# Redrawing the four order tables of a two-slot decoder kernel, with TensorE's half clock counted

## The chip, the cores and the metric

The kernel runs on one core of one Trainium2 chip. The metric is the device time of one execution in microseconds. Three runs of the kernel before gave 498.56, 496.92 and 498.24 us, so its median is 498.24 us.

The core has five engines with instruction queues of their own: PE (TensorE, matmuls and transposes), DVE (VectorE), ACT (ScalarE), POOL (GpSimd) and SP (SyncE, which only issues DMAs here). An engine executes its queue strictly in the order in which it was written. Engines wait for one another by semaphores.

## The reference, cut to what matters

Two decoder layers on an input of 4 x 512 x 256, with a layer norm behind each of six sublayers:

```
x = _layernorm(x + _L0_attn_ref(...))    # projection, 3-tap conv, gate, long conv, gate, projection
x = _layernorm(x + _L0_xattn_ref(...))   # projection of x plus the mean of the context
x = _layernorm(x + _L0_ffn_ref(...))     # ternary weights, 8-bit activations, 3-tap conv, silu
x = _layernorm(x + _L1_attn_ref(...))    # gated projection, 4-tap conv, silu, projection
x = _layernorm(x + _L1_xattn_ref(...))   # 16-head attention to 64 context rows
x = _layernorm(x + _L1_ffn_ref(...))     # fft, sparse complex weights, inverse fft: one 256x256 matrix
```

The four batch items are independent. Some things are computed once for all of them ahead of their use: the long conv's Toeplitz strip, the ternary weights, the keys and values of the context, the matrix of the last sublayer.

## The kernel before

Two batch items are in flight at any time, one in each of two slots. Slot 0 computes items 0 and 2, slot 1 items 1 and 3. Each slot has its own SBUF buffers and four PSUM banks. The one-time work is a program named `prepare`; it belongs to slot 1 and runs ahead of item 1. So slot 0 starts item 0 at once, and slot 1 starts with `prepare`.

Each engine has, for each slot, a Python generator that issues the instructions of one small step and then yields: one PSUM bank filled, one bank read, one convolution tap, one half of a layer norm. PE has 366 steps over both slots, ACT 345, DVE 542, POOL 192. `merged` (L335) weaves the two generators of an engine into its one queue by a string of zeros and ones in `MERGE` (L101 on): each digit issues the next step of slot 0 or of slot 1. Within a slot the order of steps is fixed; the strings only decide how the two slots' steps alternate. They are the whole subject of this change.

In the text below a step is written with its item (item 0, item 1 and so on) or as prepare's. The steps that matter:

- At the start. PE makes the filter of the long conv in three small products (L445, L449, L453). ACT copies the result to DRAM order and issues at L800 the DMA that spreads it into a strip (`toep_rev`, in the tile colmax). DVE reverses the strip at L1140 (prepare's step *toep*), waiting first for that DMA. DVE adds the identity at L1144 (step *xw1*), sums absolute weights at L1148 and L1152 (*wsum1*, *wsum2*), and sums the context at L1157 (*csum*), for which PE waits at L479 (*part2*).
- DVE splits three bias rows at L1127 to L1132 (*rows1*), and POOL spreads them by three DMAs at L976; the same again for four more rows (*rows0*). PE needs rows0 in the first instruction of *e* (L597).
- Item 0's first sublayer: PE projects (L636, *u*); ACT moves the banks (L883); POOL and DVE convolve (L1023, L1305, *tap*); DVE multiplies at L1310 (*v1.0*, *v1.1*); PE transposes (L657) and multiplies by the strip (L667, *y*).
- A layer norm: DVE statistics L1238, variance L1247; POOL `rstd` L999; DVE `shift` L1231; ACT L843 and POOL L1006 apply it; PE transposes the result (L583).
- The ffn: PE *g* (L693), ACT L908 and L913, DVE *ga*, *gb* (L1351, L1355), DVE `colmax` L1360, DVE amax of tokens (L1369), POOL diag L1064, PE L708, ACT copy L916 (together: the token scale), DVE *hm*, *hq* (L1383, L1386), PE *f* (L617), DVE L1393 (*sum3*).
- prepare's *fA*, *fB* (L534), *fM* (L545) on PE make the last sublayer's matrix; ACT copies fA and fB at L823, DVE reads fM at L1213.

Of the kernel before, what the change touches and what calls it, by code (L numbers as in the profile page):

```python
# [99 lines left out]

MERGE = {  # L101
    "pe":
        "101010001011010100011110111111010001100100110111010100011111111100111100000010011010110000000001"
        "010011111100110000100100011111110100111100000101110110011011101011000111111000111110011110011100"
        "000011110000110011101000111101010001011100101011111011100100010000011111011100000100010111000111"
        "11101001100001011110010101001111101000001101000101100100101011011110111000101111",
    "act":
        "010101000010001011111000000110000110011011001101010000010011111011111111110100000101111001001000"
        "000100000001010011111001111111111100001110101010111011001110110111001110011000010010001100011111"
        "011001110011000001011010001001101001001011011111011111111000000010001001011100100011101111101010"  # L110
        "01001110110110011010100110011000011001110110110001111001011",
    "dve":
        "000100000011111001110010011101010000100110010000000000010100110000111101101101110100101011011010"
        "101101110111111101000100010001001010100100101011111011110000100010100011101010010010110111111111"
        "100010001101111110011110011111111000001111001101111111011100000001011010000011111010110000001001"
        "111010001100000000111110100101000001010101001111110101000011011101111101010011000101101101011011"
        "011011011101100100000010101001001011011111111111100100000001000000010001110111111111111100101000"
        "1111010101001110100000011011101100010000101111111010000011111101",
    "pool":
        "000000110000110000000111111111110101110100000000010001000001111010001111111111111111110000001110"  # L120
        "100000110100101111000000001111111111000110011101001000111000100110001101001111011111000011110011"
        "01",
}


# [1358 lines left out]
```

How the kernel before makes its waits and increments, by code:

```python
            def wait(self, name, n):  # L301
                self.eng.wait_ge(ready[name][self.s], self.r * PER_BATCH[name] + n)
# [1 line left out]
            def full(self, name):  # L305
                self.eng.wait_ge(bank_full[self.s][TURN[name][0]], full_value(self.r, name))
                return self.psum(name)
# [1 line left out]
            def read(self, name):  # L310
                self.eng.wait_ge(bank_read[self.s][TURN[name][0]], full_value(self.r, name))
# [14 lines left out]
        def wait_job_read(eng, name):  # L327
            eng.wait_ge(job_read[READER[name]], JOB[name][1] + 1)
# [31 lines left out]
        @block.sync  # L361
# [35 lines left out]
                load("c1", ac[:, :, TAPS1], column(cb1))  # L397
                load("W_out", W_out_sb[:], chunks(W_out))
                for src, dst in ((chunks(Wk), wk_sb), (chunks(Wv), wv_sb), (column(bk), bk_sb[:]),
                                 (bv.partition_broadcast(P), bvb), (head_mask, mask_sb[:])):
                    load("kv", dst, src)
                for src, dst in ((chunks(Wq), wq_sb[:]), (column(bq), bq_sb[:]), (chunks(Wo), wo_sb[:])):
                    load("attn", dst, src)
                load("dft", dft_sb[2], chunks(dft[2 * D:3 * D]))
                load("dft", wf_nat[0], chunks(wfr))
                load("dft", wf_nat[1], chunks(wfi))
                sp.wait_ge(job_done, JOB["w2T"][0] + 1)
                load("dft", dft_sb[0], chunks(dft[0:D]))
                load("dft", dft_sb[1], chunks(dft[D:2 * D]))
                wait_job_read(sp, "part2")
# [703 lines left out]
            def need(s, n):  # L1114
                vec.wait_ge(vec_step[s], n)
```

## Time and profile before

| | |
|---|---|
| median of three runs | 498.24 us (496.92 to 498.56) |
| the profiled execution | 498.1 us, of which the span of the profile is 496.3 us |
| PE busy | 398.7 us, 80% of the span, 2064 matmuls |
| PE weight loads | 315.5 us |
| DVE busy | 373.9 us, 75%, 758 instructions |
| ACT busy | 220.6 us, 44%, 378 instructions |
| POOL busy | 199.4 us, 40%, 226 instructions |
| granted clock of PE, mean | 0.909 |

Busy time is counted from the span's start. The granted clock is a share of full speed: 1.00 is 2.4 GHz and 0.5 is 1.2 GHz; a mean between the two says what share of a stretch was spent at either. In the chain that ended last, 55% of the span is PE, 29% DVE, 6% POOL, 4% ACT and 1% DMA. Only 4% of the span is DMA work of note: the weights are read within the first 40 us.

### The profile page before, as it was taken

To read this page: it belongs to the slowest core of one execution; us is meant where nothing else is said; L and a number is where in the kernel's file an instruction comes from. 1 tells how busy PE (TensorE), PEld (TensorE's weight loads), DVE (VectorE), ACT (ScalarE), POOL (GpSimd) and SP (SyncE) were. 2 spreads that over 40 slices of the span, in tenths; PEclk is the share of its full clock that TensorE was granted. 3 is DMA by queue.
4 is the path that set the end of the run, shared out by engine and by line. 5 is a ranking of instruction groups with operands and counts; after the bars stand their busy time and mean duration, and the time that the engine had idled before them with its cause. 6 is when DMAs were issued, how large, how long until landed. Compare 5 with 4: busy or idle time off the path is not lost.

```text
span 496.3 us, 6039 instructions
## 1 busy us (share of the span) xinstructions
PE 398.7 (80%) x2064; PEld 315.5 (64%) x2064; DVE 373.9 (75%) x758; ACT 220.6 (44%) x378; POOL 199.4 (40%) x226
## 2 busy tenths in 40 slices
PE   2859998565697689999998979764354999899995
PEld 1638886454485468778786857553233888677883
DVE  2698779979899874865766778899989658656663
ACT  4413355332473155655445352835301454455434
POOL 4531625136157735410117284310728688300032
PEclk9979998975988889999999998957766999999999
DMA  5991100010000000000010100000000000000002
GB/s 147 241 314 57 44 1 0 2 42 1 1 0 0 1 0 1 1 2 1 0 44 1 44 1 1 0 1 1 0 1 0 1 0 1 1 0 1 1 2 85
DMA packets 17374, 12.92 MB, mean 26 GB/s; under 512 B 6759, under 2 KB 16320, under 8 KB 17344
## 3 DMA queue, kind: packets, MB, share of 16 engines
q1 hardware_dynamic: 16880, 12.32, 8.1%
q10 hardware_dynamic: 144, 0.20, 0.6%
q8 instruction: 17, 0.28, 0.2%
q14 instruction: 13, 0.11, 0.1%
q0 software_dynamic: 320, 0.02, 0.0%
HBM read 10.23 MB, written 2.10 MB: 25 GB/s over the span
## 4 chain that ended last, share of the span: by engine, by line
PE 55%; DVE 29%; POOL 6%; ACT 4%; issue 3%; DMA 1%; SPq 0%; POOLq 0%; ACTq 0%; DVEq 0%
PE bank L636 9%; PE bank L601 7%; PE bank L617 6%; PE bank L745 5%; PE bank L763 5%; PE bank L583 4%; DVE colmax L1360 4%; PE bank L693 4%; PE bank L667 3%; PE bank L753 3%; PE bank L734 3%; DVE stats L1238 3%; DVE pad L1351 2%; DVE pad L1355 2%; DVE arena L1386 2%
## 5 line engine op out<-in xcount | busy, mean ns | idle before, releaser
L999 POOL TENSOR_TENSOR rstd<-vareps,halfneg 128x2 f32<-128x2 f32 x48 | 34.4, 717 | 175.3 <-DVE vareps L1247 174.9
L583 PE MATMUL bank<-eye_sb,xn 128*128 128x128 f32 x128 | 22.1, 304 | 20.0 <-POOL xn L1006 19.9
L1425 DVE TENSOR_REDUCE smax<-bank 128x8 f32<-128x512 f32 x32 | 22.0, 688 | 20.5 <-PE bank L745 20.3
L843 ACT ACTIVATE xn<-res,shift,rstd 128x256 f32<-128x256 f32 x32 | 19.1, 596 | 35.0 <-DVE shift L1231 34.9
L583 PEld LDWEIGHTS bank<-eye_sb,xn 128*128 128x128 f32 x128 | 17.1, 159 | 27.4 <-issue 26.0
L745 PE MATMUL bank<-kbd,arena 128*128 128x512 f32 x64 | 33.9, 617 | 0.1
L763 PEld LDWEIGHTS bank<-vbd,arena 128*128 128x128 f32 x256 | 31.4, 192 | 3.0 <-issue 2.1
L1412 DVE SCALAR_TENSOR_TENSOR arena<-pad,acs,arena 128x512 f32<-128x512 f32 x32 | 27.7, 873 | 7.2 <-POOL arena L1084 6.7
L908 ACT ACTIVATE pad<-bank,fc,fcs 128x512 f32<-128x512 f32 x32 | 24.5, 770 | 15.9 <-PE bank L693 15.7
L763 PE MATMUL bank<-vbd,arena 128*128 128x34 f32 x256 | 31.1, 269 | 0.0
L617 PE MATMUL bank<-W_out_sb,arena 128*128 128x256 f32 x128 | 30.7, 391 | 0.2 <-ACT arena L936 0.2
L1360 DVE TENSOR_REDUCE colmax<-arena 128x512 f32<-128x2048 f32 x8 | 29.7, 3717 | 0.9 <-ACT arena L913 0.8
L617 PE MATMUL bank<-w2q,arena 128*128 128x256 bf16 x128 | 22.6, 343 | 9.2 <-DVE arena L1386 9.2
L913 ACT ACTIVATE arena<-pad 128x512 f32<-128x512 f32 x32 | 20.1, 628 | 22.1 <-DVE pad L1355 22.1
L1006 POOL TENSOR_SCALAR xn<-res,rstd,shift 128x256 f32<-128x256 f32 x32 | 20.9, 654 | 20.2 <-DVE shift L1231 20.2
L952 ACT ACTIVATE arena<-arena 128x512 f32<-128x512 f32 x32 | 20.0, 628 | 20.4 <-DVE arena L1430 20.3
L617 PEld LDWEIGHTS bank<-W_out_sb,arena 128*128 128x128 f32 x128 | 24.6, 197 | 5.0 <-ACT arena L936 1.1
L693 PE MATMUL bank<-xhi,w1q 128*128 128x512 f32 (+1 forms) x72 | 27.4, 469 | 0.3 <-DVE pad L1355 0.3
L693 PE MATMUL bank<-xlo,w1q 128*128 128x512 f32 (+1 forms) x72 | 25.0, 434 | 3.0 <-DVE xlo L1285 3.0
L1305 DVE SCALAR_TENSOR_TENSOR arena<-pad,uc,arena 128x512 f32<-128x512 f32 x24 | 21.6, 930 | 7.4 <-POOL arena L1023 6.2
L1351 DVE SCALAR_TENSOR_TENSOR pad<-bank,fcs,pad 128x511 f32<-128x511 f32 x32 | 23.7, 741 | 4.0 <-ACT pad L908 4.0
L1023 POOL TENSOR_SCALAR arena<-pad,uc 128x512 f32<-128x512 f32 x16 | 18.6, 1163 | 17.5 <-ACT pad L883 17.4
(188 smaller groups left out, 1090.4 us busy)
## 6 DMA issues: line engine op xcount, KB each, us to landing
xin<-in_x_dram SPq DMA_DIRECT2D x4, 512.0 KB, 4.1
arena<-in_L_ffn_w_dram SPq DMA_DIRECT2D x2, 1024.0 KB, 9.0
out_dram<-arena SPq DMA_DIRECT2D x8, 256.0 KB, 2.1
pad<-in_L_attn_W_in_dram SPq DMA_DIRECT2D x2, 512.0 KB, 6.1
arena<-in_L_attn_w_in_dram SPq DMA_DIRECT2D x2, 256.0 KB, 4.9
arena<-in_L_xattn_W_dram SPq DMA_DIRECT2D x1, 512.0 KB, 4.0
W_out_sb<-in_L_attn_W_out_dram SPq DMA_DIRECT2D x1, 512.0 KB, 5.6
arena<-in_dft_dram SPq DMA_DIRECT2D x2, 256.0 KB, 5.6
```

The lines of the kernel that those rows point to most:

```text
L583: last = pe.transpose(p[:, k * D + t * P:k * D + (t + 1) * P], src[:, 2 * h + t, k * P:(k + 1) * P], ident)
L601: last = pe.matmul(o, lhs[:, k, tt * P:(tt + 1) * P], weights[:, k, :], start=False, stop=k == KD - 1)
L617: last = pe.matmul(p[tt // 2][:, tt % 2 * D:(tt % 2 + 1) * D], lhs[:, k, tt * P:(tt + 1) * P], weights[:, k, :], start=row is None and k = ...
L636: last = pe.matmul(p[:, cols], w[k], buf[:, k, cols], start=n + k + h == 0, stop=n + k == 3 and cols.stop == S, skip_group_check=True)
L693: last = pe.matmul(p[:, cols], w1q[:, k, m * P:(m + 1) * P], buf[:, k, cols], start=part + k == 0, stop=part + k == 2)
L745: fill(f"s.{i}", pe.matmul(p[:], qT[s][:, g, t * P:(t + 1) * P], kbd[s][:, g, :], start=True, stop=True))
L763: last = pe.matmul(p[:, j * 2 * VW:(j + 1) * 2 * VW], pT[s][:, n % 2, c * P:(c + 1) * P], vbd[:, b, j, :], start=True, stop=True)
L908: done(act.activation(gconv[s][:, m % 4, :], p[:], ACT.Identity, bias=fc[:, m, TAPS_F:TAPS_F + 1], scale=fcs[:, m, 1:2]), "gmid", s)
L999: done(pool.tensor_tensor(rstd[s][:, 2 * h:2 * h + 2], vareps[s][:, 2 * h:2 * h + 2], halfneg[:, 0:2], ALU.pow), "rstd", s)
L1351: n = st(vec.scalar_tensor_tensor(c[:, 1:S], g[:, 0:S - 1], fcs[:, m, 0:1], c[:, 1:S], ALU.mult, ALU.add))
L1360: n = st(vec.tensor_reduce(colmax[s][:, m // 4, :], hid[s][:, m - 3:m + 1, :].rearrange("p m t -> p t m"), AX, ALU.max, apply_absolute_val ...
L1412: ins = vec.scalar_tensor_tensor(c, pad[s][:, j, 1 + tap:1 + tap + S], acs[:, j, tap:tap + 1], c, ALU.mult, ALU.add)
```

## The change

The four strings of `MERGE` are replaced by four others of the same lengths and with the same numbers of zeros and ones. Nothing else in the program changes: each engine issues the same steps, and each slot issues them in the same order. What differs is where the steps of one slot stand among those of the other: 126 of PE's 366 steps change their place in the queue (by 4 places at most), 155 of ACT's 345 (by up to 7), 212 of DVE's 542 (by up to 6), 63 of POOL's 192 (by up to 10).

```diff
 MERGE = {
     "pe":
-        "101010001011010100011110111111010001100100110111010100011111111100111100000010011010110000000001"
-        "010011111100110000100100011111110100111100000101110110011011101011000111111000111110011110011100"
-        "000011110000110011101000111101010001011100101011111011100100010000011111011100000100010111000111"
-        "11101001100001011110010101001111101000001101000101100100101011011110111000101111",
+        "101010010101101000011110111111101000110011010110100100011111111100111000010010011110100000000001"
+        "010011101111100000101000011111111101001100000101110110011001111011000111111000111101000111101101"
+        "000011110000101011110000111110100000101110010111111011001000010001101111011100000010100111000111"
+        "11101001100001011110100110001111101000100111000010100011010011011110111000111110",
     "act":
-        "010101000010001011111000000110000110011011001101010000010011111011111111110100000101111001001000"
-        "000100000001010011111001111111111100001110101010111011001110110111001110011000010010001100011111"
-        "011001110011000001011010001001101001001011011111011111111000000010001001011100100011101111101010"
-        "01001110110110011010100110011000011001110110110001111001011",
+        "101001000100010011110001001010011010101101100000101001001100111011111111110100010011110101000000"
+        "000100000010011001111011111110111100001111001011011011001101111011000110101001010000101010011111"
+        "111000110101000001011000100010110010010101111111011111111000000001000101110100011001110111110011"
+        "00001111100101011001101011010000010111010110110001111001101",
     "dve":
-        "000100000011111001110010011101010000100110010000000000010100110000111101101101110100101011011010"
-        "101101110111111101000100010001001010100100101011111011110000100010100011101010010010110111111111"
-        "100010001101111110011110011111111000001111001101111111011100000001011010000011111010110000001001"
-        "111010001100000000111110100101000001010101001111110101000011011101111101010011000101101101011011"
-        "011011011101100100000010101001001011011111111111100100000001000000010001110111111111111100101000"
-        "1111010101001110100000011011101100010000101111111010000011111101",
+        "100011000011010001110010011101010010001100000001000000110011000101110110010101110100111111100100"
+        "001101110111111101000100010001001010100100101011111111100100000011000011101000001110111011111111"
+        "100100001101111111011100011111111000001111001111011111011100000000111000000101101111110000001001"
+        "111010001100000001011111001100000101010100101011111001000010101110111110101010100010110110111010"
+        "101101101101001010000100000101110111011111111111010010000000001000010001110111111111111100101000"
+        "1111001100110110010001100011101100010000101111111100000001111111",
     "pool":
-        "000000110000110000000111111111110101110100000000010001000001111010001111111111111111110000001110"
-        "100000110100101111000000001111111111000110011101001000111000100110001101001111011111000011110011"
-        "01",
+        "100000000001100100000101111111111101110100000000100010000001111000101111111111111111110000001110"
+        "001000110100110111000000111110101111010100010101010100110100100110001101001101111111000011110011"
+        "10",
 }
```

Read as steps, the differences that the prediction speaks of are these.

- DVE, the first 17 steps. Before: w_in_lo, xlo1.0, xlo1.1 of item 0, rows1, then item 0's taps u0, u2, u0, u2 and v1.0, tap u1, then prepare's toep, xw1, wsum1, wsum2, csum, then tap u3, v1.1. After: rows1, w_in_lo, xlo1.0, xlo1.1, **toep, xw1**, the four taps, wsum1, wsum2, v1.0, csum, tap u1, tap u3, v1.1.
- ACT, the first steps: filt1 of prepare ahead of item 0's w_in_hi (L874), filt2 ahead of xhi.
- PE at the start: prepare's w1T, w2T, part2 and abssum each one place ahead of a step of item 0.
- POOL: rows1 first of all; rows0 from ahead of item 0's first layer norm (step 7) to behind it (step 11).
- PE, steps 30 to 42: prepare's v.1, fA and fM ahead of item 0's x2.0, x2.1 and x3; item 1's x1 ahead of item 0's first g. DVE: fM ahead of xlo3. Then item 1's taps and first layer norm ahead of some of item 0's ga and gb.
- Second round (items 2 and 3), DVE, steps 353 to 417: both of item 2's colmax sweeps, and its hm, hq and sum3 steps, further ahead of item 3's g steps and hm, hq. PE: item 2's f.k1 to f.k4 ahead of item 3's amax transpose instead of behind it.

## Rows read from the trace of the kernel before

**Rows 1.** The page's slices of 12.4 us: DVE's busy tenths and PE's granted clock.
```profile
DVE  2698779979899874865766778899989658656663
...
PEclk9979998975988889999999998957766999999999
```

**Rows 2.** Stretches (us): busy time of each engine (instructions), granted clock, DMA.
```profile
34.00:66.00 32.00, 32.00 (x174) 27.37 (x173) 25.42 (x66) 10.66 (x18) 13.13 (x15) 1.00 0.24 75
66.00:99.00 33.00, 25.42 (x123) 20.16 (x122) 29.61 (x45) 16.11 (x26) 10.13 (x9) 0.95 0.00 1
...
186.00:250.00 64.00, 63.19 (x376) 50.91 (x375) 40.10 (x82) 36.51 (x65) 16.96 (x18) 1.00 0.00 1
...
345.00:388.00 43.00, 21.68 (x116) 16.91 (x115) 37.37 (x64) 9.76 (x17) 23.99 (x24) 0.69 0.00 0
388.00:496.00 108.00, 100.19 (x558) 80.58 (x557) 69.67 (x166) 54.34 (x99) 39.62 (x43) 0.99 0.03 11
```

**Rows 3.** The chain that ended last, in order of time: start, us, what.
```profile
19.21 2.45 DVE arena L1305 x3
...
25.27 2.19 DVE wsum L1148
...
33.65 4.28 PE bank L667 x16
```

**Rows 4.** Timeline of the start: start, us, engine, line, out<-in [idle before <-releaser].
```profile
12.25 0.69 DVE L1285 TENSOR_TENSOR xlo<-bank,xhi 128x512 fp32r<-128x512 f32 x1 [0.83 <-ACT xhi L865]
...
12.86 0.27 DVE L1127 CAST kbd<-colmax 3x256 bf16<-3x256 f32 x1
13.03 0.55 ACTq L800 DMA_DIRECT2D colmax<-hrow  x1
...
17.29 0.75 DVE L1305 SCALAR_TENSOR_TENSOR arena<-pad,uc,arena 128x512 f32<-128x512 f32 x1 [2.64 <-POOL arena L1023]
...
23.91 0.77 DVE L1140 COPY toep<-colmax 128x384 f32<-128x384 f32 x1
24.60 0.67 DVE L1144 TENSOR_TENSOR xw<-bank,eye_sb 128x512 f32<-128x512 f32 x1
...
25.20 2.27 DVE L1148 TENSOR_REDUCE wsum<-arena 128x1 f32<-128x2048 f32 x1
...
30.51 1.87 PE L479 MATMUL bank<-xin,res 128*4 128x256 f32 x4 [6.37 <-DVE res L1159]
...
31.15 0.69 DVE L1310 TENSOR_TENSOR arena<-arena 128x512 f32<-128x512 f32 x1
```

**Rows 5.** DMA issues: tile, queue, count, KB each, median us from issue to landing.
```profile
colmax<-hrow ACTq DMA_DIRECT2D x1, 192.0 KB, 9.3
...
rows<-kbd POOLq DMA_DIRECT2D x3, 2.0 KB, 4.5
...
colmax<-in_L_attn_b_out_dram POOLq DMA_DIRECT2D x1, 1.0 KB, 2.7
```

**Rows 6.** Timeline from 34 to 63 us: POOL's row DMAs, their reader, and fB's copy.
```profile
34.96 2.39 POOL L976 DMA_DIRECT2D rows<-kbd  x3 [7.61 <-DVE kbd L1132]
...
49.90 0.55 POOL L1006 TENSOR_SCALAR xn<-res,rstd,shift 128x256 f32<-128x256 f32 x1 [0.37 <-DVE shift L1231]
...
51.30 0.27 PE L597 MATMUL bank<-rows,ones_b 128*128 128x256 bf16 x1
...
62.30 0.60 ACT L823 ACTIVATE arena<-bank 128x512 f32<-128x512 f32 x1 [2.18 <-PE bank L534]
```

**Rows 7.** Timeline at 106 us: DVE waits for item 1's second layer norm.
```profile
105.90 0.76 DVE L1238 BATCH_NORM_STATS2 stats<-bank 128x6 f32<-128x256 f32 x2 [1.78 <-PE bank L601]
```

**Rows 8.** Timeline of the second round's ffn, 365 to 386 us.
```profile
366.29 0.69 DVE L1369 TENSOR_REDUCE amax<-bank 128x4 f32<-128x512 f32 x1 [0.60 <-PE bank L701]
...
371.92 1.79 DVE L1383 TENSOR_TENSOR arena<-arena,colmax 128x512 f32<-128x512 f32 x1 [1.43 <-ACT colmax L916]
...
379.90 1.09 PE L583 MATMUL bank<-eye_sb,xn 128*128 128x128 f32 x4 [6.97 <-POOL xn L1006]
```

## The prediction, made before the changed kernel ran

> **What bounds the kernel now.** I read the slices of the page first, then the busy time by stretch, then the chain of waits, and last the timeline where the new order differs. The slices show DVE at eight tenths or more over most of 25 to 180 us, and PE's clock at full speed except in separate dips [rows 1]. By stretch, two engines take turns. From 34 to 66 us PE is busy for all 32.00 us, and from 186 to 250 us for 63.19 of 64.00: there PE is the bound, at a granted clock of 1.00. From 66 to 99 us DVE is busy 29.61 of 33.00 us, and from 345 to 388 us 37.37 of 43.00, while PE idles half of the time at a mean clock of 0.69: there DVE is the bound, and PE, cold behind pauses, only lengthens the waits. The last 108 us are PE's again, 100.19 us busy at 0.99 [rows 2]. So the half clock stands where PE is mostly not the bound, which limits what an order that counts it can win. The start is a chain too: it runs through DVE's taps, the sums of weights and the long convolution on PE [rows 3].
>
> The change moves no work between engines. Its whole effect is which stall appears and which goes, so I walk the moved steps and ask of each whether its input is there at its new place.
>
> **Part 1, the start: DVE waits for the strip.** Today DVE ends xlo1.1 at 12.25 + 0.69 = 12.94 us, splits the bias rows until about 14.7, and starts the first tap at 17.29. The strip's DMA is issued at 13.03 and takes 9.3 us to land, so it is there at 22.3; toep starts at 23.91 and never waits [rows 4, 5]. In the new order toep stands in front of the first tap. DVE, with rows1 and xlo done at about 13.3, then stands until 22.3, and with it all that is queued behind: the taps, v1.0, both weight sums and csum. From 22.3 it has to do toep 0.77, xw1 0.67, four taps at 0.75 (3.00), two sums at 2.27 (4.54), v1.0 0.69, csum about 0.84 (an entry of the size of a tap, 0.75, bounds it as well), two more taps 1.50, v1.1 0.69 [rows 4]. That is 12.7 us; consecutive rows overlap by some 0.06 us each, so about 12.1, and v1.1 ends near 34.5 us. Today it ends at 31.15 + 0.69 = 31.84. That is +2.7 us. Part of today's later work is already inflated by POOL (three taps of the chain take 2.45 us in place of 2.25 [rows 3]), which is why the delay isn't the full stall.
>
> PE's next work, part2, waits for csum and so starts about 2.2 us later than 30.51, behind a longer pause. Today it runs for 1.87 us [rows 4] and the strip product behind it, 4.28 us, at full clock [rows 3]. With the pause longer, the change back to full clock comes later, and the first microsecond or two of that product run at half speed: I add 0.8. Together +3.5 us at the end of the long convolution. Bounds: +2.0, if the strip lands a microsecond sooner and nothing runs cold; +5.0, if half of the product does. Nothing absorbs it: from 34 to 66 us PE has no idle time [rows 2].
>
> The other moves of the start cost nothing. ACT serves filt1 before w_in_hi, so w_in_lo and xlo come later, but PE's third product reads xlo only some 2 us after it begins u.0; xlo1.1 moves from 12.94 to about 13.3, with about 0.8 us of cover left. If that cover is gone, PE is late by as much, one for one.
>
> The Trainium skill, DMA: Bandwidth & Descriptors, section Anatomy of one DMA, gives a fixed 2.0 us and bytes over 436 GB/s, which for this strip is 2.5 us, an estimate from the page. By that rule the strip would land at 15.5, before the first tap, and this part would cost nothing. The same page's section Issuing engines are not separate DMA queues says that all issuers share the 16 DMA engines. The measured 9.3 us decides for the second.
>
> **Part 2, 48 to 66 us: rows0 and fM.** POOL issues rows0's three DMAs at 34.96 today, takes 2.39 us for it, and they land 4.5 us later in the median; the reader starts at 51.30, far behind. In the new order they are issued behind item 0's xn, which ends at 49.90 + 0.55 = 50.45 [rows 6]. The last lands between 50.45 + 1.9 + 2.7 = 55.1 and 50.45 + 1.9 + 4.5 = 56.9 us (in today's time; 2.7 us is the landing of a small POOL load on a quiet queue [rows 5], 1.9 the part of 2.39 before the third issue ends). PE meanwhile does fA, moved ahead of e: its reader is due at about 51.3 + 3.5 = 54.8. So PE waits 0.3 to 2.1 us, the whole PE queue behind it; I take 0.8. fM now follows fB directly and needs ACT's copy of fB, 0.60 us [rows 6], where two transposes stood between: +0.7 on PE.
>
> **Part 3, 66 to 106 us: item 1 goes first.** Because x3 stands behind fM and item 1's x1 ahead of g, item 0's ga and gb start later, and DVE, the bound here, loses about 1.4 us by 85 us (fM's 0.7 included). In return item 1's layer norm no longer stands behind three of item 0's conv steps of about 0.75 each, and that removes DVE's wait of 1.78 us at 105.90 [rows 7]. Net -0.4 us; bounds -1.0 and +1.4 (nothing returned).
>
> **Part 4, second round, 320 to 388 us.** DVE is the bound. The new order sends item 2's token scale and its hm, hq ahead of item 3's g steps, so PE can do f.k1 to f.k4 before item 3's amax, and DVE has hq steps to do while PE transposes amax: the 0.60 us wait goes. Item 2's sum3 and statistics then stand ahead of item 3's hm.0 and fill most of its 1.43 us wait: -0.9. Item 2's shift comes before item 3's hq steps and not between them, which takes about 0.8 us off the wait of 6.97 us that PE has for x4 at 379.90 [rows 8]. Sum -2.3 us; bounds 0 (DVE's total is what it is, and a new wait of the same size appears) and -3.5. From 388 us PE is the bound, so what is won here stays won.
>
> **Elsewhere**, from 186 to 320 us and behind 388, swaps are between steps that both wait for PE: each gives one slot what it takes from the other, and PE's sum stays. I count them at nothing; the cover is PE's full queue, and where it has a hole a swap costs or wins one step, 0.6 to 1.9 us.
>
> **Sum.** +3.5 + 0.8 - 0.4 - 2.3 = +1.6 us on the profiled execution's 498.1 us, which is 0.14 us under the median of the runs: 499.7 us. fM's wait is within part 3.
>
> **The rivals.**
> 1. *The start costs nothing.* The strip's DMA lands early, or the start has slack that I don't see. If it lands as fast as the quiet 2.7 us [rows 5], at 15.7, the term of +3.5 goes: 496.2 us, faster. Against it is that the bulk of the weights moves in these same microseconds, and moves by the same places in both kernels. It decides if the landing comes before about 18 us.
> 2. *Slower outright.* rows0 lands late (+2.1), the second round gives nothing back (0 for -2.3), the start as computed: 498.1 + 3.5 + 2.1 - 0.4 = 503.3 us. The mechanism is one: the new order trusts DMAs to land at once, puts an in-order engine behind each, and the delay goes into a PE that has no idle time up to 66 us. It decides from about 2 us of PE wait at e.
> 3. *The half clock is avoided.* If the order keeps PE from pausing, cold stretches go. A slice of 12.4 us that reads 8 tenths (0.80 to 0.90) has spent about 2 x 0.15 x 12.4 = 3.7 us at the half clock [rows 1], which costs 1.9 us where PE is the bound; two such fewer than today give 498.1 + 1.6 - 3.8 = 495.9 us. For it: the mean clock of 0.69 from 345 to 388 us. Against: PE is idle there because of DVE [rows 2].
>
> The Trainium skill, TensorE: Matmul & The Clock Gate, Part 1, says that the clock is throttled by default and that activity releases it. By that rule the longer pause at the start speaks against this change; the row of part2 alone doesn't show how much.
>
> **How the numbers follow.** My sum, 0.45, give or take 1.5 us: it lies across the bound of 0.3% (1.5 us, about what a measurement of this kernel can tell from no change), half slower and half same. Rival 1 0.17, rival 3 0.15 (both faster), rival 2 0.23 (slower). That gives faster 0.32, same 0.22, slower 0.46. The range holds rivals 1 to 3 nearly to their centres: 495.5 to 503.8 us; the likeliest case's own is 498.2 to 501.2.
>
> **What would show it.** Right: DVE idle from 13 to 22 us in front of L1140, released by the strip's DMA; v1.1 ending near 34.5; PE waiting for rows at L597 near 58 us; no wait of DVE in front of item 1's second layer norm; x4 of item 2 earlier against the end than today. Wrong: the first tap before 18 us; a toep step that doesn't wait; a start that ends where it does now. The sum is wrong also if swaps counted at nothing, some 400 of them, add up.

## The result and the profile after

The changed kernel takes 494.44 us (median of six runs, 492.68 to 495.02) against 497.69 us for the kernel before on the same chip: a ratio of 0.9925, 95% interval 0.9897 to 0.9953, so about 3.7 us less (3.3 by the medians). The forecast was 499.7 us, slower: it has the wrong sign, and the time lies 1.1 us under its range. The profiled execution has a span of 492.7 us against 496.3.

The slices of the page of the kernel after, and the stretches of [rows 2] in it (columns as there):

```profile
DVE  3298388999899795685657677899998758657664
...
PEclk9959989977789889999999999977758999999999
```

```profile
34.00:66.00 32.00, 31.01 (x162) 26.16 (x161) 21.46 (x51) 9.32 (x14) 10.12 (x11) 0.95 0.23 74
66.00:99.00 33.00, 29.61 (x142) 23.57 (x142) 29.50 (x48) 16.43 (x27) 11.83 (x12) 0.95 0.00 1
186.00:250.00 64.00, 62.63 (x360) 49.17 (x359) 41.92 (x89) 37.62 (x65) 19.80 (x21) 1.00 0.00 1
345.00:388.00 43.00, 25.71 (x133) 18.62 (x132) 40.50 (x75) 11.50 (x19) 23.86 (x26) 0.77 0.00 0
```

Against [rows 1], DVE is down from 6 to 2 tenths in the second slice, from 12.4 us on, and from 7 to 3 in the fifth; PE's clock in the third fell from 7 to 5. The last stretch is the other way round: DVE is busy 40.50 of 43.00 us where it was 37.37 [rows 2], and PE 25.71 for 21.68. The start got worse and the second round's ffn better.

Following one step after another in both traces gives the running account (after minus before, same step): +2.7 us behind the start, +5.5 at 94 us, +3.6 at 116 us and, but for swapped steps, up to 245 us, +2.8 at 272 us, +2.2 at 312 us, and then -3.3 at 388 us and -3.6 at the end. So 5.5 us of gain are made between 312 and 388 us, and the early part loses nearly what I had said. Two single traces carry an error of their own: in the twelve runs below that leave the order of the start as it was, the same step at 49 us lies between 1.5 us earlier and 0.6 us later than in the trace of the kernel before.

**The start went as forecast.** The chain of waits of the kernel after, and DVE's timeline at the start:

```profile
11.73 0.38 ACT hrow L797
12.14 9.53 DMA colmax<-hrow
21.87 0.89 issue
22.76 0.68 DVE xw L1144
23.44 2.65 DVE arena L1305 x4
26.09 2.19 DVE wsum L1148
...
36.02 4.58 PE bank L667 x16
```

```profile
21.69 1.15 DVE L1140 COPY toep<-colmax 128x384 f32<-128x384 f32 x1 [9.46 <-DMA colmax<-hrow]
...
31.93 1.87 PE L479 MATMUL bank<-xin,res 128*4 128x256 f32 x4 [8.85 <-DVE res L1159]
...
33.23 0.69 DVE L1310 TENSOR_TENSOR arena<-arena 128x512 f32<-128x512 f32 x1
```

DVE stands 9.46 us for the strip's DMA, which now is part of the chain; v1.1 ends at 33.92 (forecast 34.5, before 31.84); the strip product takes 4.58 us where it took 4.28 [rows 3].

**48 to 68 us did not.** The timeline of the kernel after, PE's reader of rows0, and what held fM:

```profile
57.52 0.27 PE L597 MATMUL bank<-rows,ones_b 128*128 128x256 bf16 x1
...
63.60 2.35 POOL L981 TENSOR_TENSOR W_in_lo<-pad,W_in_top 128x1024 fp32r<-128x1024 f32 x1
63.67 2.30 DVE L1231 SCALAR_TENSOR_TENSOR shift<-mv,rstd 128x2 f32<-128x2 f32 x1 [0.81 <-POOL rstd L999]
66.06 1.02 ACT L855 ACTIVATE xn<-bank,shift,rstd 128x256 f32<-128x256 f32 x2 [2.02 <-DVE shift L1231]
66.97 0.59 ACT L823 ACTIVATE arena<-bank 128x512 f32<-128x512 f32 x1
...
67.62 1.74 PE L545 MATMUL bank<-arena 128*128 128x256 f32 x4 [2.59 <-ACT arena L823]
```

PE comes to L597 without a wait. But fM waits 2.59 us for fB's copy, not 0.7: ACT has to do item 0's normalization (L855) first, that waits for DVE's shift, and this tiny step (two elements per partition) lasts 2.30 us and ends 0.02 us behind POOL's 128x1024 split (L981), which began 0.07 us before it. The step of the same item in the kernel before took 0.16 us.

**The second round's ffn.** DVE's and PE's rows of the kernel after that answer to [rows 8]:

```profile
351.36 0.90 DVE L1383 TENSOR_TENSOR arena<-arena,colmax 128x512 f32<-128x512 f32 x1
352.84 0.60 DVE L1386 TENSOR_SCALAR arena<-arena 128x512 bf16<-128x512 f32 x1
...
368.91 0.88 DVE L1393 SCALAR_TENSOR_TENSOR res<-bank,amax,xn 128x256 f32<-128x256 f32 x2 [0.31 <-PE bank L617]
...
375.42 1.09 PE L583 MATMUL bank<-eye_sb,xn 128*128 128x128 f32 x4 [0.60 <-POOL xn L1006]
...
383.80 0.88 DVE L1393 SCALAR_TENSOR_TENSOR res<-bank,amax,xn 128x256 f32<-128x256 f32 x2 [0.49 <-PE bank L617]
```

and the same instructions in the kernel before, with two waits that I had not listed:

```profile
334.49 0.75 DVE L1351 SCALAR_TENSOR_TENSOR pad<-bank,fcs,pad 128x511 f32<-128x511 f32 x1 [0.94 <-ACT pad L908]
335.61 0.75 DVE L1351 SCALAR_TENSOR_TENSOR pad<-bank,fcs,pad 128x511 f32<-128x511 f32 x1 [0.37 <-ACT pad L908]
351.26 1.79 DVE L1383 TENSOR_TENSOR arena<-arena,colmax 128x512 f32<-128x512 f32 x1
354.29 1.17 DVE L1386 TENSOR_SCALAR arena<-arena 128x512 bf16<-128x512 f32 x1
387.09 0.88 DVE L1393 SCALAR_TENSOR_TENSOR res<-bank,amax,xn 128x256 f32<-128x256 f32 x2 [3.05 <-PE bank L617]
```

DVE's steps 348 to 418, the same 71 in both kernels, are the cleanest account. From the end of the step ahead of them they take 62.13 us before and 56.60 after. Of the 5.53 us, 3.36 are idle time ahead of these steps that is gone (3.95 to 0.59), and 2.17 are instructions that got shorter, because POOL runs beside others of them: item 2's hm.0 took 1.79 and takes 0.90, its hq.0 1.17 and 0.60, item 3's hm.0 1.79 and 1.07, against one hq that grew from 0.42 to 1.51. POOL's rows beside item 2's hm.0, before and after:

```profile
351.24 2.94 POOL L1069 TENSOR_TENSOR arena<-arena,colmax 128x512 f32<-128x512 f32 x2 [2.84 <-ACT colmax L916]
```

```profile
350.44 1.27 POOL L1069 TENSOR_TENSOR arena<-arena,colmax 128x512 f32<-128x512 f32 x1 [0.25 <-ACT colmax L916]
```

Before, POOL's first instruction (1.26 us) starts together with hm.0 and so holds it for nearly its whole length; after, it starts 0.92 us ahead of it. Three forms of instruction are stretched in these 71 steps, in both traces, and each long one overlaps a POOL instruction that had begun first and ends a fixed time behind it: L1383 0.54 to 0.55 us, L1386 0.28 to 0.29 us, L1231 0.02 us.

### The profile page after: what moved, and what is told of

Same layout as the page of the kernel before. It is cut to its first block, busy times and chain, and to the rows that moved or that the text cites. A ratio compares the mean times of both kernels' runs of the same rounds, so it can differ in the third digit from the quotient of the medians.

```text
span 492.7 us, 6038 instructions
## 1 busy us (share of the span) xinstructions
PE 399.2 (81%) x2064; PEld 313.3 (64%) x2064; DVE 370.9 (75%) x758; ACT 220.5 (45%) x377; POOL 195.9 (40%) x226
## 4 chain that ended last, share of the span: by engine, by line
PE 41%; DVE 35%; POOL 9%; issue 6%; ACT 5%; DMA 2%; SPq 1%; POOLq 0%; ACTq 0%; DVEq 0%
PE bank L601 5%; DVE colmax L1360 5%; PE bank L745 5%; PE bank L763 5%; PE bank L617 5%; DVE stats L1238 4%; PE bank L636 4%; DVE pad L1355 3%; PE bank L583 3%; DVE pad L1351 3%; PE bank L753 3%; DVE arena L1386 3%; PE bank L667 2%; POOL xn L1006 2%; DMA colmax<-hrow 2%
## 5 line engine op out<-in xcount | busy, mean ns | idle before, releaser
L617 PE MATMUL bank<-w2q,arena 128*128 128x256 bf16 x128 | 23.0, 339 | 19.5 <-DVE arena L1386 19.5
L617 PE MATMUL bank<-W_out_sb,arena 128*128 128x256 f32 x128 | 31.0, 392 | 2.9 <-ACT arena L936 2.9
L617 PEld LDWEIGHTS bank<-w2q,arena 128*128 128x128 bf16 x128 | 14.4, 121 | 27.2 <-DVE arena L1386 15.1
L1006 POOL TENSOR_SCALAR xn<-res,rstd,shift 128x256 f32<-128x256 f32 x32 | 22.6, 707 | 21.7 <-DVE shift L1231 21.7
L617 PEld LDWEIGHTS bank<-W_out_sb,arena 128*128 128x128 f32 x128 | 24.5, 197 | 7.9 <-issue 3.5
L693 PE MATMUL bank<-xhi,w1q 128*128 128x512 f32 (+1 forms) x72 | 25.5, 440 | 3.9 <-DVE pad L1355 3.9
L693 PE MATMUL bank<-xlo,w1q 128*128 128x512 f32 (+1 forms) x72 | 23.6, 412 | 3.3 <-DVE xlo L1285 3.3
L1238 DVE BATCH_NORM_STATS2 stats<-res 128x6 f32<-128x256 f32 x64 | 24.0, 417 | 0.9
```

The source lines that it names most:

```text
L617: last = pe.matmul(p[tt // 2][:, tt % 2 * D:(tt % 2 + 1) * D], lhs[:, k, tt * P:(tt + 1) * P], weights[:, k, :], start=row is None and k = ...
L693: last = pe.matmul(p[:, cols], w1q[:, k, m * P:(m + 1) * P], buf[:, k, cols], start=part + k == 0, stop=part + k == 2)
L1006: done(pool.tensor_scalar(xn[s][:, t, :], res[s][:, t, :], rstd[s][:, t:t + 1], shift[s][:, t:t + 1], ALU.mult, ALU.add), "xn_even", s)
L1238: k = st(vec.bn_stats(stats[s][:, t, :], tile(t)))
```

## The experiments

The edits are all to the strings of `MERGE`. A group below is a run of neighbouring steps of one engine behind which both orders have issued the same steps; so each group can be taken from either kernel. Its place is the time of its first step in the kernel before. Lists of steps give the slot's program in front of the colon (P for prepare, 0 to 3 for the item) and T. for a transpose. Each comparison is with the kernel before on the same chip; 0.001 is 0.5 us. In the first four kernels every line behind `MERGE` has a number lower by one.

**Which part of the change does what.** The start undone in the changed kernel, as DVE's first steps (PE's, ACT's and the other POOL steps of the first 36 us go back as well):

```diff
-P:rows1 0:w_in_lo 0:xlo1.0 0:xlo1.1 P:toep P:xw1 0:taps P:wsum1 P:wsum2 0:v1.0
+0:w_in_lo 0:xlo1.0 0:xlo1.1 P:rows1 0:taps 0:v1.0 0:tap P:toep P:xw1 P:wsum1 P:wsum2
```

> The changed kernel with the order of its first 36 us put back as before (all four engines; rows0 stays late). Theory A (the start costs what its wait for the strip costs): in the changed trace the end of the long convolution's first output lies 2.7 us later than before, so this runs 2.7 us under the changed kernel's 494.4, 491.7 us, against the kernel before -6 us. Rival B (the start's delay is absorbed later on, by waits that would have come anyway): 494.4 us, no difference. Rival C (the later clock phases turn over with any shift of the start): anywhere between 490 and 497, and then the gain of the ffn stretch at 345 to 388 us is changed as well.

Measured 0.9894 (0.9877 to 0.9912), 491.85 us. By the ratios that is 1.5 us under the changed kernel, where the forecast was 2.7, and the two intervals overlap: this run alone doesn't tell theory A from a smaller cost. The strip's place alone, in the kernel before:

```diff
     "dve":
-        "000100000011111001110010011101010000100110010000000000010100110000111101101101110100101011011010"
+        "000110000001111001110010011101010000100110010000000000010100110000111101101101110100101011011010"
```

> The kernel before with one step of one engine moved: DVE reverses the strip (L1140) ahead of the first tap, not behind the sixth step. Theory A: DVE stands from about 14.7 to 22.3 us for the strip's DMA and the whole kernel is 2.5 to 3.5 us slower, 500.5 us. Rival B (slack in the start): 497.7 us, same. Rival (the strip lands sooner if asked sooner): the wait ends before 18 us.

Measured 1.0071 (1.0055 to 1.0087), 3.5 us more: the forecast of part 1, with its size. The timeline of this kernel shows the wait alone:

```profile
21.78 1.11 DVE L1139 COPY toep<-colmax 128x384 f32<-128x384 f32 x1 [7.90 <-DMA colmax<-hrow]
```

The second ffn alone, in the kernel before (shown: PE's groups; ACT 7, DVE 16 and POOL 3 go with them):

```diff
-3:T.x2.0 2:g.3 | 3:T.x2.1 3:e 2:g.4 | 3:T.x3.0 2:g.6 | 3:T.x3.1 2:g.7 | 3:g.7 2:scale 2:f.k0
+2:g.3 3:T.x2.0 | 2:g.4 3:T.x2.1 3:e | 2:g.6 3:T.x3.0 | 2:g.7 3:T.x3.1 | 2:scale 2:f.k0 3:g.7
-3:amax 2:f.k1 2:f.k2 2:f.k3 3:scale 2:f.k4 2:f.k5 .. | 2:T.x4.0 3:f.k0
+2:f.k1 2:f.k2 2:f.k3 2:f.k4 3:amax 2:f.k5 .. 3:scale | 3:f.k0 2:T.x4.0
```

> The kernel before with only the moved steps of the second round's ffn stretch (312 to 388 us of the trace before), all four engines. Theory A (this stretch is where the gain is, and its size was underrated): -6.2 us, 491.5 us. My forecast's term was -2.3 us, 495.4 us. Rival C (the gain needs the other changes, whose shift moves PE's clock phases): under -2 us.

Measured 0.9883 (0.9864 to 0.9901), 5.8 us less. And the changed kernel with that stretch put back:

> The changed kernel with the second round's ffn stretch put back as before. Theory A: all that is left are the start's cost and small swaps, so 494.4 + 6.2 = 500.6 us, slower than the kernel before by 2.9 us. Rival (the gain is spread over all the swaps): near 497, between the two kernels.

Measured 1.0088 (1.0071 to 1.0105): without this stretch the change is a loss of 4.4 us, where I expected 2.9. These two settle which term was wrong.

**Where in the ffn the gain is, and whose it is.** The stretch in two, at 345 us:

> The kernel before with only the moved steps whose place in it lies between 312 and 345 us (PE 4 groups, ACT 7, DVE 10, no POOL). Theory A, the gain of the second ffn is two gains that add up, about 2.1 us won ahead of 345 us and 3.5 us behind it: 494.6 us against 496.8. Theory B, only the whole stretch gives it, since an order won early is lost again at DVE's waits for the token scales: no change, 496.8.

> The kernel before with only the moved steps between 345 and 388 us (PE 3 groups, DVE 6, POOL 3). Theory A, two gains that add up: 3.5 us less, 493.3, with DVE's wait at L1386 for the last x4 transpose gone and PE's wait for it shorter. Theory B, this stretch gains only what my prediction gave the whole, 2.3: 494.5. Theory C, the part ahead of it is what makes item 2's inputs come early enough: less than 1 us, 496.

Measured 0.9934 (0.9913 to 0.9956) and 0.9946 (0.9929 to 0.9963): 3.3 and 2.7 us, which add up to the 5.8 within their errors. Theory A holds, with the first half larger and the second smaller than I had them. In the first, DVE's idle time over the 71 steps falls by 1.53 us (the waits of 0.94 and 0.37 us go), in the second by 1.47.

DVE's order alone:

> The kernel before with only DVE's moved steps between 312 and 388 us; PE, ACT and POOL keep the old order. Theory A, the gain is DVE's: DVE is the bound there, and its own order does most of it: 4 to 5.5 us less, 492 to 493. Theory B, DVE is held by POOL's order (the shared work of rstd, shift and the token scale) and by PE's: 1 to 2 us less or a loss, 495 or more.

Measured 1.0066 (1.0049 to 1.0084): 3.3 us more. DVE is the bound there, and yet its better order loses when the others keep theirs. Its new waits (DVE's timeline of this kernel, then PE's):

```profile
321.10 3.62 DVE L1360 TENSOR_REDUCE colmax<-arena 128x512 f32<-128x2048 f32 x1 [1.92 <-ACT arena L913]
334.75 1.41 DVE L1351 SCALAR_TENSOR_TENSOR pad<-bank,fcs,pad 128x511 f32<-128x511 f32 x2 [1.00 <-ACT pad L908]
339.36 3.62 DVE L1360 TENSOR_REDUCE colmax<-arena 128x512 f32<-128x2048 f32 x1 [1.23 <-ACT arena L913]
...
375.66 0.88 DVE L1393 SCALAR_TENSOR_TENSOR res<-bank,amax,xn 128x256 f32<-128x256 f32 x2 [4.34 <-PE bank L617]
```

```profile
368.60 1.08 PE L701 MATMUL bank<-eye_sb,colmax 128*128 128x128 f32 x4 [12.20 <-DVE colmax L1365]
```

PE has item 3's amax transpose ahead of item 2's f.k1, as before, while DVE now does item 3's colmax behind item 2's hq. So PE stands 12.20 us, f.k1 to f.k7 behind it, and DVE pays 4.34 us at sum3. The reverse, PE's and ACT's moves up to 345 us without DVE's:

> Only PE's and ACT's moves of 312 to 345 us, with DVE in the old order. Theory A, the orders gain only where they agree, as DVE's alone lost 3 us: no gain or a loss, 1.000 to 1.003. Theory B, PE's order is what gains (item 2's g earlier), and DVE follows for itself: 1.5 to 3 us less (0.995).

Measured 1.0069 (1.0057 to 1.0081): a loss of 3.4 us, more than I expected. DVE's moves without the others' lose, and so do PE's and ACT's without DVE's, while up to 345 us all three engines together win 3.3 (the two kernels that lose are not exact halves of one: DVE's goes on to 388 us). And all but POOL's three groups:

> The moves of 312 to 388 us on PE, ACT and DVE, with POOL in the old order. Theory A, the gain is one of dependences, DVE fed in the order in which PE and ACT now deliver; POOL's three groups matter only where DVE waits for rstd: 1 to 2 us less gain, so 492 to 493 against 496.8 (0.991). Theory B, much of it is that POOL's order keeps its large steps out of DVE's (the hm.0 steps at half their length): the gain is mostly gone, 495 (0.997).

Measured 0.9905 (0.9892 to 0.9918): 4.7 us less, theory A. POOL's order would be worth about 1.1 us, but the interval overlaps that of the whole stretch (0.9864 to 0.9901), so the times alone don't show it. The traces do: over the 71 steps DVE's instructions lost 0.87 us where in the second ffn alone they lost 2.28. POOL's order sets beside which instructions of DVE it runs.

**The stretch of rows0 and fM.** The moves that start between 36 and 76 us:

> The kernel before with only the moved steps between 36 and 76 us: rows0 late on POOL, and fM, x2 and x3 reordered on PE, DVE and ACT. Theory A: rows0 costs nothing, and the wait of fM for the copy of fB (2.6 us in the changed kernel) is mostly made up for by 100 us, since DVE bounds that stretch: 0.5 to 1.5 us more, 497.8. Theory B: the wait passes through whole, 2.6 us more, 499.4. Theory C: nothing, 496.8.

Measured 1.0052 (1.0034 to 1.007): 2.6 us more, theory B. The text above says too much of this kernel: POOL's group with rows0 begins at 35.0 us and stayed where it was, so the run shows fM's place and what goes with it. It has the same picture as the changed kernel:

```profile
59.30 2.34 POOL L981 TENSOR_TENSOR W_in_lo<-pad,W_in_top 128x1024 fp32r<-128x1024 f32 x1
59.37 2.29 DVE L1231 SCALAR_TENSOR_TENSOR shift<-mv,rstd 128x2 f32<-128x2 f32 x1 [0.81 <-POOL rstd L999]
...
63.31 2.07 PE L545 MATMUL bank<-arena 128*128 128x256 f32 x4 [2.58 <-ACT arena L823]
```

rows0 by itself, in the kernel before:

```diff
     "pool":
-        "000000110000110000000111111111110101110100000000010001000001111010001111111111111111110000001110"
+        "000000100001110000000111111111110101110100000000010001000001111010001111111111111111110000001110"
```

> The kernel before with only POOL's rows0 DMAs moved behind item 0's first layer norm. In the changed kernel fA stands ahead of e and covers their landing. Theory A: without fA ahead, PE stands at L597 for them, 2 us and more, and as PE is the bound up to 66 us it shows in the end: 1.5 to 2.5 us more (1.004). Theory B: the wait is there but DVE, bound from 66 us, absorbs it: 1.000. Theory C: they land in time even so, no wait.

Measured 1.0099 (1.0072 to 1.0127): 4.9 us more from three 2 KB DMAs, twice what I expected and more than the strip's 3.5 us. PE's timeline of this kernel:

```profile
54.32 0.27 PE L597 MATMUL bank<-rows,ones_b 128*128 128x256 bf16 x1 [3.00 <-issue]
54.43 1.05 PE L601 MATMUL bank<-xw,xT 128*128 128x256 f32 x4
55.29 0.40 PE L597 MATMUL bank<-rows,ones_b 128*128 128x256 bf16 x1
55.49 1.91 PE L601 MATMUL bank<-xw,xT 128*128 128x256 f32 x4
57.19 0.42 PE L597 MATMUL bank<-rows,ones_b 128*128 128x256 bf16 x1
57.41 1.68 PE L601 MATMUL bank<-xw,xT 128*128 128x256 f32 x4
```

PE stands 3.00 us. The timeline names no releaser, but the third DMA is issued at 51.3 us and all three land 2.9 to 3.0 us behind their issue, the last so at 54.2 to 54.3, just ahead of PE's start. Behind the pause its clock is at the lower level for a while (0.80 in the mean from 51.3 to 60 us, where the kernel before has 1.00), and the same product takes 1.91 us for 1.03. The shift is 3.0 us at the first of e, 4.7 behind fB, and 4.2 to the end. In the changed kernel rows0 is just as late; there the cover is fA. Undone there:

> The changed kernel with only rows0 put back to its early place on POOL. Theory A, fA in front of e covers rows0: no difference from the changed kernel, 0.9925 of the time before. Theory B, its late issue costs something by another way (POOL's queue, W_in_lo behind it): 1 us less, 0.990.

Measured 0.9938 (0.9923 to 0.9952), which can't be told from the changed kernel's 0.9925: no difference. In the changed kernel the last of the three DMAs is issued at 54.6 us and they land 2.8 to 3.1 us after their issue, so at 57.4 to 57.7; PE comes at 57.52, with 0.2 us of waiting on its queue. So the cover by fA holds to within a few tenths of a microsecond.

**The rest.**

> The kernel before with all moved steps of the first 36 us on all engines, rows0 left early. Theory A, the start's loss is the wait for the strip, and the other moves there do nothing: 3.6 us more, as with the strip alone (1.007). Theory B, the moves of PE and ACT there give back half: 1.5 to 2 us more (1.0035), which is what the start costs inside the changed kernel.

Measured 1.0067 (1.0053 to 1.008), theory A: the whole start costs what the strip's place costs.

> The kernel before with only the moved steps between 76 and 240 us (PE 7 groups, ACT 14, DVE 10, POOL 3). Theory A: these moves are what gives back part of the start's and of fM's loss in the changed kernel, and they gain 1 to 2 us alone as well: about 0.997 of the time before. Theory B: they only give back what was lost ahead of them, since they let item 1 in while item 0 is late; alone they change nothing, 1.000.

> The kernel before with only the moved steps between 240 and 300 us. The shift of the changed kernel falls by 0.9 us there. Theory A: 0.9 us less, 0.998. Theory B: PE bounds that stretch, and the 0.9 is given back: 1.000, as my prediction had it (elsewhere 0).

Measured 0.9983 (0.9963 to 1.0002) and 0.9981 (0.9962 to 1.0): some 0.9 us each, neither told apart from nothing for certain.

> The changed kernel with all that lies ahead of 76 us put back (the strip, rows0, fM, x2, x3, the first g and item 1's u). If the stretches add up (second ffn -5.7, 240 to 300 -0.9, 76 to 240 -1, behind 388 us 0), it is the fastest of all, 489 to 490 against 496.8 (0.985). Rival: what is put back only moves losses behind 76 us, and it stands with the two best so far, 491 (0.988).

Measured 0.9841 (0.9812 to 0.987), 489.36 us, span 488.1: the fastest of all, 7.9 us under the kernel before. The terms add up within their errors (-5.8, -0.9 and -0.9 give -7.6). It is the changed kernel without the late strip, the late rows0 and the early fM.

## Why the prediction was wrong

**Part 1 (+3.5)** was right in mechanism and size: 3.5 us with the strip alone, 3.3 with the whole start. DVE waits, v1.1 is 2.1 us later, part2 1.4, PE is colder behind (the strip product ends 2.7 us later), and nothing absorbs it before 66 us. In the five traces with the late strip that end lies 1.5 to 3.2 us behind the kernel before. What I quoted from the Trainium skill, DMA: Bandwidth & Descriptors, section Anatomy of one DMA, is a fit for DMAs that POOL issues, and this one is ACT's; the two traces have it at 9.3 and 9.5 us with the DMA engines 0.98 to 0.99 busy from 12 to 36 us.

**Part 2 (+0.8 for rows0)** was wrong, and by luck without harm. What failed in it is the landing: I had the third issue at 1.9 us behind xn's end and 2.7 to 4.5 us on top; the third issue begins 1.1 us behind the first, and the landing takes 2.8 to 3.1. In the time of the kernel before, that is 54.3 to 54.6 us, ahead of e's 54.8. I also had wrong the price if the cover fails: I gave 2.1 us at most, and alone it is 4.9, because PE pays again at half clock. My rival 2 had the right mechanism at less than half its price.

**fM (+0.7)** was mis-sized: the wait is 2.6 us. I looked at the copy's own 0.60 us and not at what stands ahead of it in ACT's queue, nor at POOL's step beside DVE's shift. The stretch costs 2.6 us alone. **Part 3 (-0.4)** was to come out of it: 1.9 us are given back between 94 and 116 us in the changed kernel (+5.5 to +3.6), DVE's wait at L1238 [rows 7] is gone, and so the sum at 116 us, +3.6, was close to my +3.9, from terms of other sizes.

**Part 4 (-2.3)** is the step that failed and turned the sign: the stretch measures -5.8 alone. Two things were left out of it. (1) I named the stretch from 320 us on, but listed three waits that all lie behind 365; the waits of 0.94 and 0.37 us at 334 us fall too, and the half ahead of 345 us alone is worth 3.3 us. (2) Durations: I took DVE's work as fixed ("DVE's total is what it is"), but 2.2 of its 58.2 us were instructions held up beside POOL's, which another order avoids. Behind those steps little is added: the wait at item 3's sum3 fell from 3.05 to 0.49 us, but one of 1.15 us for POOL at L1386 is new, and other steps came closer to those of POOL. Even my bound of -3.5 lay short.

**Elsewhere (0)** has -0.9 from 240 to 300 us, and the stretch from 76 to 240 us, which overlaps part 3, another -0.9; neither can be told apart from nothing for certain. The last sentence of the prediction warned of it.

The sum from single runs is +3.3 +2.6 -0.9 -0.9 -5.8 = -1.7 us; measured are -3.7 (and -3.1 with rows0 undone, which is the same kernel in effect). The 1.5 to 2 us between them lie with the start: on top of the kernel with the start undone (0.9894) it costs 1.5 to 2.2 us, where alone it costs 3.3 to 3.5, though the intervals are nearly as wide as the difference. The traces of these two kernels, the same but for the start, show where the cost is given back. The steps of the changed kernel lie 4.0 us later at 35 us and up to 176, 2.7 us later from 180 us, and 1.9 us later from 375 us to the end. At both drops PE runs products of *f* behind a pause, and less of them at the lower clock level. At the first it is item 1's, in the kernel with the start undone (where L616 is L617) and in the changed one:

```profile
175.36 4.30 PE L616 MATMUL bank<-w2q,arena 128*128 128x256 bf16 x20
```

```profile
179.41 2.95 PE L617 MATMUL bank<-w2q,arena 128*128 128x256 bf16 x20
```

The granted clock over them is 0.54 and 0.79. The kernel with rows0 undone has the same drops (4.5, 3.3 and 2.6 us later than with the start undone). So rival C of the first experiment holds in part: a shifted start changes which products behind it run cold. These are single traces, and why the clock is back sooner there stays open.

Rivals 1 and 3 had the right sign for the wrong reasons. The start did cost. As to the half clock, the mean grant rose from 0.909 to 0.915, but the second ffn alone won its 5.8 us at 0.912, in a stretch where the busy engine is DVE (59.97 us of the 62.5 from 317.5 us, with PE at 35.43), and DVE's own 71 steps account for 5.3 of them: 3.0 us of waits and 2.3 of shorter instructions. So most of the gain of this stretch isn't the half clock. Up to 2 us that are given back behind the late start are, but they only lessen a loss.

## What to carry to other kernels

Where two streams share in-order engines, judge a reordering over the whole stretch in which the busiest engine runs both, and sum its idle time and its durations there; three waits picked from a timeline gave 2.3 us where the stretch held 5.8. An order is one object over all engines: DVE's moves alone lost 3.3 us, PE's and ACT's up to 345 us alone lost 3.4, up to 345 us the three together won 3.3, and the whole stretch on all engines won 5.8. A small DMA moved late in a stretch where TensorE is the bound costs its landing and then the cold clock behind it (4.9 us for three of 2 KB), unless a long product stands in front of its reader.

## What the runs showed of the hardware

- A DVE instruction of two elements per partition (L1231) took 2.30 and 2.29 us in two kernels, each time ending 0.02 us behind a 128x1024 instruction of POOL that had begun 0.07 us before it. In the changed kernel 40 of its 48 instances take 0.14 to 0.16 us, and the other seven 0.30 to 1.22. The Trainium skill, SBUF — State Buffer, section SBUF: two separate sides, says that the port pair which VectorE and GpSimd share is an exclusive lock for a whole instruction, among others for a VectorE instruction with two SBUF inputs against a GpSimd instruction that reads SBUF. These rows agree. Longer ones are stretched too: L1383 from 0.68 to 1.79 us, L1386 from 0.42 to 1.51. In the 71 steps of the second ffn every stretched one ends a fixed time behind a POOL instruction that had begun first: 0.02 us (L1231), 0.28 to 0.29 us (L1386) or 0.54 to 0.55 us (L1383). No run moves POOL away by itself; with POOL's old order and all else of the stretch new, these steps gained 0.87 us in their durations for 2.28.
- A pause of 3.00 us of PE cost 4.7 us by the end of fB: the products behind it ran at 1.91 and 1.68 us where they take 1.03.
- The strip's DMA of 192 KB took 9.3 and 9.5 us from issue to landing in the two kernels, with the DMA engines 0.99 and 0.98 busy from 12 to 36 us. The three of rows0, 2 KB each on POOL's queue, landed in 2.8 to 3.1 us in the changed kernel, with the DMA engines 0.18 busy from 36 to 66 us.
- The same 20 products of L617 took 4.30 us at a mean clock of 0.54 behind one pause and 2.95 us at 0.79 behind another, in two kernels that differ in their first 36 us alone.
